# A recommender kernel on one core: bounded gathers over a pre-filled buffer in block 0, and a dense part with another tile order, an interleaved second layer and a row-wise last layer

## The chip, the cores and the metric

One core of one Trainium2 chip runs the whole program, inputs in HBM and a [512] vector of f32 as output. The metric is the time of one execution in microseconds (us). Engines are named PE (TensorE), ACT (ScalarE), DVE (VectorE), POOL (GpSimd) and SP (SyncE).

## The reference

B = 512 users, a history of L = 200 items each, embeddings of E = 64, tables of V = 12500 rows. Ids are drawn up to about 100000 in most columns, and a lookup beyond the table takes its last row, so about seven of eight lookups give row 12499.

```python
target_video = item_g[:, 0]
hist_emb = item_emb[0][hist_ids]                        # [512, 200, 64]
attn_in = concat([q, hist_emb, q - hist_emb, q * hist_emb])
score = mlp3(attn_in, A1, a1, A2, a2, A3, a3)           # 256 -> 256 -> 128 -> 1, relu
w = softmax(where(mask <= 0, -1e9, score)) * mask; w = w / max(w.sum(-1), 1e-6)
hist_att = (w[..., None] * hist_emb).sum(1)
author_pool = mean_pool(item_emb[1][author_ids], mask)
tag_pool = mean_pool(item_emb[7][tag_ids], mask)
base = concat([18 category embeddings, u_num, i_num, c_num, hist_att,
               author_pool, tag_pool, target_video * hist_att, target_video - hist_att])  # 1664
xl = base
for k in range(3): xl = base * (xl * cross_w[k]).sum(-1) + cross_b[k] + xl
deep = mlp3(base, D1, d1, D2, d2, D3, d3)               # 1664 -> 512 -> 256 -> 256
out = concat([xl, deep]) @ Wh + bh
```

## The kernel before, in words

Each engine has a program written out by hand, and semaphores join them.

**History part.** The 512 users go in 16 blocks (NBLK) of 2 x 16. A block has 25 chunks (CH) of 128 rows and two halves: POOL gathers one chunk and half by one indirect DMA (`gather`, L414; block loop L425 to L441), 50 per block, 800 in all, into the one buffer `emb`. From the second block on, every fourth chunk waits until PE has transposed the group of four chunks that stood there (L430). PE works eight steps a block (`steps`, L611): two users' first attention layer (L536), counts for the pooled tables (L548), second layer (L573), scores (L582), the spread of the softmax weights (L598), the transposes of one group of chunks (L524), and, every second block, a pooling product of 98 matmuls (L558); ACT does relus and copies, DVE weights, one-hots, softmax and the weighted sums. SP loads masks and moves scores (L370).

**The last row.** Since most lookups hit one row, a copy of table 0 in HBM, `spare`, has 128 more rows, each a copy of the last one, and partition p clamps its ids to V-1+p (`cap`). The copy is ten DMAs on ACT's queue (L799 to L805), after ACT's small loads (L778 to L796). In block 0 the first C0 = 12 chunks are gathered from the table itself, with ids clamped to V-1 (L1018); before chunk 12 POOL waits for `copied` (L433).

**Tables.** Two tables are split into three bf16 parts in SBUF, by ACT (L811, L817) and DVE (L1096, L1103), from seven slices and one tag slice that SP loads (L338 to L362), three slots in turn. The first table (`parts[0]`) is needed until the fourth pooling product (pl_ok = Q = 4), the second (`parts[1]`) until the eighth, the last (pl_ok = 8).

**Dense part.** `base` and the first KE = 5 tiles of D1 (`D1e`, loaded at L445 by POOL, after pl_ok = 4 and all history gathers) lie in the first table's place; the other 8 tiles of D1 (`D1l`), D2, D3 and a broadcast part of Wh lie in the second's, and are loaded by SP after pl_ok = 8 (L389 to L393): the late loads, `ld_late`. POOL gathers 17 category fields, 4 gathers each, two fields to a tile of 128 features (L446 to L451). PE walks the 13 tiles in the order ORDER (L305; KNUM = 9, KATT = 10, KPOOL = 11, KMIX = 12): `base_tile` transposes a tile (L695), ACT copies it (L965), `deep1` multiplies it into the four accumulators of the first layer (L706), `cross` gives the cross sums (L713). The loop (L726 to L745) is

```python
for n in range(1, KT):
    if ORDER[n] >= KE:
        pe.wait_ge(ld_late, 64)
    if ORDER[n] == KATT: ...
    elif n < KT - 1:
        base_tile(ORDER[n])
        if n >= 3 and m < PB // 2: spread(NBLK - 1, m, BWB) ...
        deep1(ORDER[n - 1])
```

Last come the twelve cross products, the last tile, its layer, the second layer (L757) with the sums of the cross part between its two halves (L762), and the last layer as 8 products with one column (L768), an addition, a transpose (L771), a copy and the output's DMA (L395).

## Time and profile before

| | |
|---|---|
| median of 3 runs | 1141.02 us (1139.97 to 1141.79) |
| the profiled execution | 1144.84 us, span 1143.0 us |
| busy: PE / ACT / DVE / POOL | 1048.8 / 755.0 / 622.0 / 850.0 us |
| POOL's indirect DMAs | 776 + 24 into emb, 68 into base, 4 into tv |
| mean granted PE clock | 0.971 |

Times in the profile are us from the start of the span. Busy time says how long an engine worked, not whether anything waited for it; the waits say who was late; the chain follows the last instruction back to what released it. A DMA of POOL counts as busy while its descriptors are made, not while its data moves.

### The profile page before, as it was taken

Reading aid. Unit: us, or ns where it says so; the run is one execution under the profiler, and the core shown is the slowest. Engines: PE = TensorE matmul, PEld = TensorE weight load, DVE = VectorE, ACT = ScalarE, POOL = GpSimd, SP = SyncE. Lnnn points to the kernel's source line nnn. Section 1 sums busy time; section 2 is a strip of 40 time slices with the busy share of each in tenths; the row PEclk is TensorE's granted clock in tenths of the full one; section 3 lists DMA queues with packets and bytes.
Section 4 is the critical chain, followed back from the end, with each engine's and each line's share of the span. In section 5 each row is a group of like instructions: output and inputs, shape, how many; then the busy total and the mean of one; then the engine's idle time right before and its main releaser. Section 6 shows DMA issues by size and latency. Waiting matters only on the chain.

```text
span 1143.0 us, 24230 instructions
## 1 busy us (share of the span) xinstructions
PE 1048.8 (92%) x7362; PEld 706.1 (62%) x7362; DVE 622.0 (54%) x1756; ACT 755.0 (66%) x1812; POOL 850.0 (74%) x883
## 2 busy tenths in 40 slices
PE   2349999999999999999999999999999999999798
PEld 1236667666676667666766577656766676657443
DVE  6155664666556663766465545656365646555311
ACT  1468886788658884888577666767478758766111
POOL 7687777777777777777777777777777777777771
PEclk9879999999999999999999899999999999989899
DMA  9851111111111111111111111111111111115631
GB/s 169 82 138 24 27 29 29 44 29 46 29 46 26 45 29 45 29 44 29 28 29 28 29 30 28 29 29 28 31 28 28 29 29 29 28 27 73 133 26 8
DMA packets 52448, 47.57 MB, mean 42 GB/s; under 512 B 19233, under 2 KB 36866, under 8 KB 52178
## 3 DMA queue, kind: packets, MB, share of 16 engines
q0 software_dynamic: 28240, 29.94, 15.4%
q1 hardware_dynamic: 21562, 12.57, 4.3%
q10 hardware_dynamic: 2504, 3.33, 1.0%
q8 instruction: 69, 1.13, 0.4%
q14 instruction: 73, 0.60, 0.2%
HBM read 45.37 MB, written 3.23 MB: 43 GB/s over the span
## 4 chain that ended last, share of the span: by engine, by line
POOL 40%; PE 35%; issue 14%; DMA 6%; ACT 3%; ACTq 1%; DVE 1%; POOLq 0%; SPq 0%; DVEq 0%
POOL emb L415 37%; PE ps L573 12%; PE ps L536 6%; PE ps L548 6%; DMA embT<-in_L_rec_item_emb 5%; PE ps L706 3%; POOL parts L415 3%; PE ps L558 2%; PE ps L582 2%; PE ps L524 2%; PE ps L598 1%; ACT h L853 1%; ACT idT L834 1%; PE ps L757 1%; DMA Wn<-in_L_rec_bc 0%
## 5 line engine op out<-in xcount | busy, mean ns | idle before, releaser
L415 POOL DMA_INDIRECT emb<-spare,istage x776 | 751.7, 969 | 240.8 <-issue 234.8
L573 PE MATMUL ps<-h,A2s 128*128 128x400 f32 x1024 | 410.2, 524 | 7.5 <-ACT h L870 6.4
L853 ACT ACTIVATE h<-ps,qbias 128x200 f32<-128x200 f32 x1024 | 353.7, 433 | 77.6 <-PE ps L536 77.6
L1132 DVE TENSOR_TENSOR oh_lo<-ps,idT 100x1024 bf16<-100x1024 bf16 x256 | 176.4, 689 | 240.2 <-PE ps L548 231.6
L573 PEld LDWEIGHTS ps<-h,A2s 128*128 128x128 f32 x1024 | 180.1, 196 | 106.0 <-issue 23.3
L548 PEld LDWEIGHTS ps<-oh_hi,oh_lo 100*128 100x128 bf16 x2048 | 180.7, 130 | 92.7 <-issue 78.9
L548 PE MATMUL ps<-oh_hi,oh_lo 100*128 100x98 bf16 x2048 | 218.3, 286 | 16.3 <-ACT cnt L863 16.0
L536 PE MATMUL ps<-embT,wq 64*128 64x200 f32 x2048 | 215.9, 349 | 10.3 <-issue 9.3
L870 ACT ACTIVATE h<-ps,vecT 128x400 f32<-128x400 f32 x256 | 153.8, 601 | 85.6 <-PE ps L573 85.5
L536 PEld LDWEIGHTS ps<-embT,wq 64*128 64x128 f32 x2048 | 174.5, 191 | 47.7 <-issue 29.8
L863 ACT ACTIVATE cnt<-ps 128x392 bf16<-128x392 f32 x256 | 129.3, 505 | 59.9 <-PE ps L548 51.7
L1132 DVE TENSOR_TENSOR oh_hi<-ps,idT 100x784 bf16<-100x784 bf16 x256 | 141.9, 554 | 0.0
L1123 DVE SCALAR_TENSOR_TENSOR wq<-A1p,qT,ps 128x256 f32<-128x256 f32 x256 | 115.0, 476 | 49.3 <-PE ps L536 44.1
L1186 DVE CUSTOM_DVE_ANT_0 junk<-ps,embT 128x200 bf16<-128x200 f32 x256 | 83.0, 362 | 77.0 <-PE ps L598 77.0
L524 PE MATMUL ps<-ident,emb 128*128 128x128 f32 x400 | 71.5, 291 | 21.4 <-DMA emb<-in_L_rec_item_emb,istage 11.2
L524 PEld LDWEIGHTS ps<-ident,emb 128*128 128x128 f32 x400 | 46.6, 149 | 66.8 <-issue 42.3
L845 ACT ACTIVATE embT<-ps 128x512 f32<-128x512 f32 (+1 forms) x112 | 61.5, 549 | 13.0 <-PE ps L524 13.0
L558 PEld LDWEIGHTS ps<-parts,cnt 128*128 128x128 bf16 x784 | 64.9, 98 | 4.9 <-issue 4.1
L558 PE MATMUL ps<-parts,cnt 128*128 128x192 bf16 x784 | 66.0, 246 | 1.1 <-ACT cnt L863 1.1
L881 ACT ACTIVATE srow<-ps,a3c 128x400 f32<-128x400 f32 x64 | 38.0, 595 | 32.5 <-PE ps L582 32.5
L582 PE MATMUL ps<-h,A3s 128*32 128x400 f32 x512 | 56.8, 516 | 0.5
L706 PE MATMUL ps<-cnt,parts 128*128 128x512 f32 x104 | 48.9, 617 | 1.2 <-ACT cnt L965 1.2
(167 smaller groups left out, 501.5 us busy)
## 6 DMA issues: line engine op xcount, KB each, us to landing
emb<-spare,istage POOLq DMA_INDIRECT x776, 2.4
spare<-in_L_rec_item_emb ACTq DMA_DIRECT2D x8, 384.0 KB, 11.8
embT<-in_L_rec_item_emb SPq DMA_DIRECT2D x6, 448.0 KB, 22.1
cnt<-in_L_rec_item_emb SPq DMA_DIRECT2D x6, 448.0 KB
Sc<-srow SPq DMA_DIRECT2D x128, 3.1 KB
parts<-in_L_rec_D SPq DMA_DIRECT2D x1, 2048.0 KB, 11.9
parts<-in_L_rec_D POOLq DMA_DIRECT2D x1, 1280.0 KB, 6.7
parts<-in_L_rec_A SPq DMA_DIRECT2D x2, 256.0 KB, 6.7
```

The costliest lines, as they stand in the source:

```text
L415: pool.indirect_dma_start(out=dst, out_offset=None, in_=table, in_offset=bass.IndirectOffsetOnAxis(ap=idx, axis=0)).then_inc(done, 16)
L524: i = nc.tensor.transpose(ps[:, BTR, P * n:P * n + P], emb[:, c, :], ident[:, :])
L536: i = mm(ps[:, BZ1 + 2 * (j % 2) + h, L * m:L * m + L], wq[E * h:E * h + E, j % 2, P * m:P * m + P], embT[E * h:E * h + E, u, L * j:L * j ...
L548: i = mm(ps[:, BCN, v:VS * NHI:VS], oh_lo[0:LH, j % 2, 2 * v + h, :], oh_hi[0:LH, j % 2, 2 * v + h, :], start=(h == 0), stop=(h == 1))
L558: i = mm(ps[:, bank, 0:3 * E], cnt[:, hi, :], parts[t][:, hi, :], start=(hi == 0), stop=(hi == NHI - 1))
L573: i = mm(z2, A2s[:, c, :], h1[:, j % 2, c, :], start=(c == 0), stop=(c == HK - 1))
L706: i = mm(ps[:, m, :], w[:, P * m:P * m + P], baseT[:, kf, :], start=(n == 0), stop=(n == KT - 1))
L853: i = nc.scalar.activation(h1[:, j % 2, m, L * h:L * h + L], ps[:, BZ1 + 2 * (j % 2) + h, L * m:L * m + L], ACT.Relu, bias=bias)
L863: nc.scalar.activation(cnt[:, :, v0:v0 + VS], ps[:, BCN, 0:VS * NHI].rearrange("p (h v) -> p h v", v=VS), ACT.Copy).then_inc(cn_mv, 1)
L870: nc.scalar.activation(h2[:, j % 4, :], ps[:, BZ2, 0:2 * L], ACT.Relu, bias=vecT[:, R_A2:R_A2 + 1]).then_inc(h2_ok, 1)
L1123: v.scalar_tensor_tensor(out=wq[:, j % 2, :], in0=A1p[:, :], scalar=q, in1=kA1, op0=ALU.mult, op1=ALU.add).then_inc(wq_ok, 1)
L1132: i = v.tensor_tensor(oh[0:LH, j % 2, :, :].rearrange("l v (m d) -> l v m d", d=2), kiota[0:LH, comp, 0:n].rearrange("l (m d) -> l m d", d ...
```

## The change

- Block 0 gathers all its chunks from the table itself with ids clamped to V-1 and a bound of V-2, so that rows with the last index are skipped; ACT has filled `emb` with the last row before (`lrow`, `fill`, `filled`), seven fills of four chunks.
- The copy to `spare` moves from ACT's queue to SP's, between the tag slice and slice 3; POOL waits for it ahead of block 1 in place of chunk 12.
- D1e's load moves from POOL, ahead of the category gathers, to SP, after the score moves of block 8.
- ORDER is (0, 9, 1, 11, 2, 3, 4, 5, 10, 6, 12, 7, 8) in place of (0, 1, 2, 3, 4, 9, 11, 5, 10, 6, 12, 7, 8).
- The last tile is copied in two halves by ACT and DVE; the second layer goes input tile by input tile for both output tiles; the last layer makes two rows of 256 users, with the cross part added by four matmuls, copied by ACT and DVE, and one contiguous output.

Declarations of semaphores and two asserts are left out:

```diff
@@ -107,6 +108,7 @@
         cap = sb("cap", [P, 1])
+        lrow = sb("lrow", [P, 2 * E])
         spare = nc.dram_tensor("spare", [V + P, E], F32).ap()
@@ -188,7 +190,7 @@
         xrow = h2[:, :, :].rearrange("p a b -> p (a b)")[:, 0:B]
-        finT = pen[0:Q, 0:P]
+        frow = h2[:, :, :].rearrange("p a b -> p (a b)")[0:1, B:2 * B]
         tvq = tv[:, :, :].rearrange("p (a b) e -> p b a e", a=2)
@@ -297,12 +304,11 @@
         CROWS = V // (NCOPY * P) * P
-        C0 = 12
         assert 2 * SG * E * NT * 3 <= 2 * NHI * 3 * E and 6 * QL <= (NHI * 3 * E // 2) // NSL * NT
...
         KNUM, KATT, KPOOL, KMIX = F_NUM // P, F_ATT // P, F_POOL // P, F_MUL // P
-        ORDER = (0, 1, 2, 3, 4, KNUM, KPOOL, 5, KATT, 6, KMIX, 7, 8)
+        ORDER = (0, KNUM, 1, KPOOL, 2, 3, 4, 5, KATT, 6, KMIX, 7, 8)
         assert sorted(ORDER) == list(range(KT)) and NCAT == 18
@@ -359,6 +365,13 @@
             load_slices(NSL, NS2)
+            for n in range(NCOPY):
+                r = slice(CROWS * n, CROWS * (n + 1))
+                sp.dma_start(spare[r, :].rearrange("(p b) e -> p (b e)", p=P),
+                             item_emb[0, r, :].rearrange("(p b) e -> p (b e)", p=P)).then_inc(copied, 16)
+            r = slice(CROWS * NCOPY, V)
+            sp.dma_start(spare[r, :], item_emb[0, r, :]).then_inc(copied, 16)
+            sp.dma_start(spare[V:V + P, :], item_emb[0, V - 1:V, :].to_broadcast([P, E])).then_inc(copied, 16)
             load_slices(3, NSL)
@@ -382,7 +395,10 @@
                 move_scores(i + 2, False)
-            with sp.Fori(NT + 2, NBLK) as b:
+            move_scores(2 * Q, False)
+            sp.wait_ge(pl_ok, Q)
+            sp.dma_start(D1e, D1[0:P * KE, :].rearrange("(k p) n -> p k n", p=P)).then_inc(ld_d1e, 16)
+            with sp.Fori(2 * Q + 1, NBLK) as b:
                 move_scores(b, False)
@@ -391,8 +407,8 @@
             sp.dma_start(wh2, Wh[FEAT:, :].rearrange("(a n) o -> a (n o)", a=1).to_broadcast([P, H3])).then_inc(ld_late, 16)
-            sp.wait_ge(finT_ok, 1)
-            sp.dma_start(out.rearrange("(q p) -> q p", p=P), finT).then_inc(out_ok, 16)
+            sp.wait_ge(frow_ok, 2)
+            sp.dma_start(out.rearrange("(a n) -> a n", a=1), frow).then_inc(out_ok, 16)
             sp.wait_ge(out_ok, 16)
@@ -411,6 +427,11 @@
+            def gather_known(dst, idx, done):
+                pool.indirect_dma_start(out=dst, out_offset=None, in_=item_emb[0],
+                                        in_offset=bass.IndirectOffsetOnAxis(ap=idx, axis=0),
+                                        bounds_check=V - 2, oob_is_err=False).then_inc(done, 16)
+
             def gather(dst, table, idx, done):
@@ -429,12 +450,16 @@
                         pool.sem_inc(turns, 1)
-                    if first and c == C0:
-                        pool.wait_ge(copied, 16 * (NCOPY + 2))
+                    if first and c % 4 == 0:
+                        pool.wait_ge(filled, c // 4 + 1)
                     for h in range(2):
-                        gather(emb[:, c, E * h:E * h + E], item_emb[0] if first and c < C0 else spare, istage[:, u, h, c:c + 1], got[c])
+                        if first:
+                            gather_known(emb[:, c, E * h:E * h + E], istage[:, u, h, c:c + 1], got[c])
+                        else:
+                            gather(emb[:, c, E * h:E * h + E], spare, istage[:, u, h, c:c + 1], got[c])
             gather_block(0, 0, True)
+            pool.wait_ge(copied, 16 * (NCOPY + 2))
             with pool.Fori(1, NBLK - 1, 2) as b:
@@ -442,7 +467,6 @@
             pool.wait_ge(cat_ok, 1)
-            pool.dma_start(D1e, D1[0:P * KE, :].rearrange("(k p) n -> p k n", p=P)).then_inc(ld_d1e, 16)
             for f in range(NCAT):
@@ -692,17 +716,22 @@
                 for q in range(Q):
-                    i = nc.tensor.transpose(ps[:, DEEP[n % 2], P * q:P * q + P],
+                    half = n == KT - 1 and q >= Q // 2
+                    i = nc.tensor.transpose(ps[:, BTR if half else DEEP[n % 2], P * q:P * q + P],
                                             base[:, q, P * kf:P * kf + P], ident[:, :])
-                i.then_inc(bT, 1)
-
-            def deep1(kf):
+                    if n == KT - 1 and q == Q // 2 - 1:
+                        i.then_inc(bT, 1)
+                i.then_inc(bT_last if n == KT - 1 else bT, 1)
+
+            def deep1(kf, ms=range(M1)):
                 n = POS[kf]
...
                     pe.wait_ge(ach, 2)
+                if n == KT - 1:
+                    pe.wait_ge(bT_half, 1)
                 w = D1e[:, kf, :] if kf < KE else D1l[:, kf - KE, :]
-                for m in range(M1):
+                for m in ms:
                     i = mm(ps[:, m, :], w[:, P * m:P * m + P], baseT[:, kf, :], start=(n == 0), stop=(n == KT - 1))
@@ -748,31 +777,52 @@
             base_tile(ORDER[-1])
-            deep1(ORDER[-1])
+
+            def deep2(kf):
+                pe.wait_ge(ach, 2 + kf + 1)
+                for m in range(M2):
+                    i = mm(ps[:, DEEP[m], :], D2s[:, kf, P * m:P * m + P], g1[:, kf, :], start=(kf == 0), stop=(kf == M1 - 1))
+                    if kf == M1 - 1:
+                        i.then_inc(pe_e, 1)
+
+            deep1(ORDER[-1], range(M1 - 1))
             cross(ORDER[-1]).then_inc(x_ok, 1)
-            for m in range(M2):
-                for kf in range(M1):
-                    if m == 0:
-                        pe.wait_ge(ach, 2 + kf + 1)
-                    i = mm(ps[:, DEEP[m], :], D2s[:, kf, P * m:P * m + P], g1[:, kf, :], start=(kf == 0), stop=(kf == M1 - 1))
-                i.then_inc(pe_e, 1)
-                if m == 0:
-                    pe.wait_ge(x_mv, 1)
-                    for q in range(Q):
-                        i = mm(ps[:, BWB, 4 * q:4 * q + 4], xrow[:, P * q:P * q + P], xsum[:, :], start=True, stop=True)
-                    i.then_inc(xs_ok, 1)
+            deep2(0)
+            deep1(ORDER[-1], range(M1 - 1, M1))
+            deep2(1)
+            pe.wait_ge(x_mv, 1)
+            for q in range(Q):
+                i = mm(ps[:, BWB, 4 * q:4 * q + 4], xrow[:, P * q:P * q + P], xsum[:, :], start=True, stop=True)
+            i.then_inc(xs_ok, 1)
+            deep2(2)
+            deep2(3)
             pe.wait_ge(v3_ok, M2)
+            pe.wait_ge(ach, 2 + M1 + 1)
+
+            def head(kf, start, stop):
+                for r, bank in enumerate((BTR, BWB)):
+                    if kf == 0 and r == 1:
+                        pe.wait_ge(fin_ok, 1)
+                    i = mm(ps[0:1, bank, 0:HALF], v3[:, kf:kf + 1], g2[:, kf, HALF * r:HALF * r + HALF], start=start, stop=stop)
+                return i
+
+            head(0, True, False)
+            for q in range(Q):
+                mm(ps[0:1, (BTR, BWB)[q // 2], P * (q % 2):P * (q % 2) + P], fin[:, 4, q:q + 1], ident[:, :], start=False, stop=False)
             pe.wait_ge(ach, 2 + M1 + M2)
-            for q in range(Q):
-                for kf in range(M2):
-                    i = mm(ps[:, BTR, q:q + 1], g2[:, kf, P * q:P * q + P], v3[:, kf:kf + 1], start=(kf == 0), stop=(kf == M2 - 1))
-            i.then_inc(pe_e, 1)
-            pe.wait_ge(fin_ok, 1)
-            nc.tensor.transpose(ps[0:Q, BWB, 0:P], fin[:, 11, :], ident[:, :]).then_inc(pe_e, 1)
+            head(1, False, True).then_inc(pe_e, 1)
...
         def _(act):
+
+            for h in range(2):
+                act.dma_start(lrow[:, E * h:E * h + E], item_emb[0, V - 1:V, :].to_broadcast([P, E])).then_inc(ld_lrow, 16)
+
+            def fill(g):
+                c0, c1 = 4 * g, min(4 * g + 4, CH)
+                nc.scalar.activation(emb[:, c0:c1, :], lrow[:, :].unsqueeze(1).to_broadcast([P, c1 - c0, 2 * E]),
+                                     ACT.Copy).then_inc(filled, 1)
@@ -795,14 +845,6 @@
                 col += d
-
-            for n in range(NCOPY):
-                r = slice(CROWS * n, CROWS * (n + 1))
-                act.dma_start(spare[r, :].rearrange("(p b) e -> p (b e)", p=P),
-                              item_emb[0, r, :].rearrange("(p b) e -> p (b e)", p=P)).then_inc(copied, 16)
-            r = slice(CROWS * NCOPY, V)
-            act.dma_start(spare[r, :], item_emb[0, r, :]).then_inc(copied, 16)
-            act.dma_start(spare[V:V + P, :], item_emb[0, V - 1:V, :].to_broadcast([P, E])).then_inc(copied, 16)
@@ -929,6 +971,9 @@
+            act.wait_ge(ld_lrow, 32)
+            for g in range(TG):
+                fill(g)
             act.wait_ge(consts, 5)
@@ -962,7 +1007,8 @@
                 act.wait_ge(bT, n + 1)
-                nc.scalar.activation(baseT[:, kf, :], ps[:, DEEP[n % 2], :], ACT.Copy).then_inc(bT_mv, 1)
+                w = B if n < KT - 1 else HALF
+                nc.scalar.activation(baseT[:, kf, 0:w], ps[:, DEEP[n % 2], 0:w], ACT.Copy).then_inc(bT_mv, 1)
                 if n == 0:
@@ -971,6 +1017,8 @@
                 nc.scalar.activation(g2[:, m, :], ps[:, DEEP[m], :], ACT.Relu, bias=vecT[:, R_D2 + m:R_D2 + m + 1]).then_inc(ach, 1)
+            act.wait_ge(pe_e, 4 + M1 + M2 + 1)
+            nc.scalar.activation(frow[:, HALF:B], ps[0:1, BWB, 0:HALF], ACT.Copy).then_inc(frow_ok, 1)
@@ -1015,8 +1063,7 @@
             dve.wait_ge(setE, 1)
-            v.tensor_scalar(istage[:, 0, :, 0:C0], hidx[:, :, 0:C0], float(V - 1), None, ALU.min)
-            v.tensor_scalar(istage[:, 0, :, C0:CH], hidx[:, :, C0:CH], cap[:, 0:1], None, ALU.min).then_inc(staged, 1)
+            v.tensor_scalar(istage[:, 0, :, :], hidx[:, :, 0:CH], float(V - 1), None, ALU.min).then_inc(staged, 1)
             v.tensor_scalar(istage[:, 1, :, :], hidx[:, :, CH:2 * CH], cap[:, 0:1], None, ALU.min).then_inc(staged, 1)
@@ -1337,6 +1384,8 @@
                                        op1=ALU.add, accum_out=v3[:, kf:kf + 1]).then_inc(v3_ok, 1)
+            dve.wait_ge(bT_last, 1)
+            v.tensor_copy(baseT[:, ORDER[-1], HALF:B], ps[:, BTR, HALF:B]).then_inc(bT_half, 1)
             dve.wait_ge(x_ok, 1)
@@ -1350,11 +1399,9 @@
             link(v.tensor_tensor(f(10), f(9), f(3), ALU.mult))
-            link(v.tensor_scalar(f(4), f(10), kk[:, 2:3], bhc[:, 0:1], ALU.add, ALU.add))
+            v.tensor_scalar(f(4), f(10), kk[:, 2:3], bhc[:, 0:1], ALU.add, ALU.add).then_inc(fin_ok, 1)
             dve.wait_ge(pe_e, 5 + M1 + M2)
-            v.tensor_tensor(f(11), ps[:, BTR, 0:Q], f(4), ALU.add).then_inc(fin_ok, 1)
-            dve.wait_ge(pe_e, 6 + M1 + M2)
-            v.tensor_copy(finT, ps[0:Q, BWB, 0:P]).then_inc(finT_ok, 1)
+            v.tensor_copy(frow[:, 0:HALF], ps[0:1, BTR, 0:HALF]).then_inc(frow_ok, 1)
```

## Rows read from the trace of the kernel before

**Rows 1.** The page: busy time by engine, and the chain that ended last.
```profile
PE 1048.8 (92%) x7362; PEld 706.1 (62%) x7362; DVE 622.0 (54%) x1756; ACT 755.0 (66%) x1812; POOL 850.0 (74%) x883
...
POOL 40%; PE 35%; issue 14%; DMA 6%; ACT 3%; ACTq 1%; DVE 1%; POOLq 0%; SPq 0%; DVEq 0%
```
**Rows 2.** The waits: engine, line <- waited for: us in total, times, longest.
```profile
POOL emb L415 <- issue: 242.1, 794, 0.3
...
ACT parts L811 <- DMA embT<-in_L_rec_item_emb: 26.6, 6, 12.8
...
POOL emb L415 <- DMA spare<-in_L_rec_item_emb: 4.5, 1, 4.5
...
POOL emb L415 <- PE ps L524: 1.5, 5, 0.3
```
**Rows 3.** Windows of the tail: stretch, length, busy us by engine, PEclk, DMA share, GB/s.
```profile
1067.00:1072.60 5.60, 0.00 (x0) 0.00 (x0) 2.11 (x8) 0.00 (x0) 4.36 (x5) 0.82 1.01 219
1072.60:1077.60 5.00, 4.92 (x9) 2.59 (x10) 0.00 (x0) 0.60 (x1) 3.78 (x5) 0.52 1.04 212
...
1079.50:1123.70 44.20, 43.14 (x155) 20.03 (x152) 7.58 (x41) 5.27 (x9) 31.29 (x33) 1.00 0.33 27
```
**Rows 4.** Timeline of the start, POOL and ACT: start, us, engine, line, op.
```profile
10.91 0.96 POOL L415 DMA_INDIRECT emb<-in_L_rec_item_emb,istage  x1 [0.30 <-issue]
...
11.30 0.28 ACTq L796 DMA_DIRECT2D Wn<-in_L_rec_bc  x1
...
23.45 1.28 ACT L934 ACT_TABLE_LOAD   x1 [23.45 <-DVE h L994]
```
**Rows 5.** Timeline of PE, last block.
```profile
1003.11 0.47 PE L524 MATMUL ps<-ident,emb 128*128 128x128 f32 x1 [2.18 <-DMA emb<-spare,istage]
```
**Rows 6.** Timeline of the tail, all engines.
```profile
1034.48 0.92 POOL L445 DMA_DIRECT2D parts<-in_L_rec_D  x1
...
1061.79 1.07 PE L695 MATMUL ps<-ident,parts 128*128 128x128 f32 x8
...
1063.69 2.54 SPq L393 DMA_DIRECT2D parts<-in_L_rec_Wh  x1
...
1072.68 1.09 PE L695 MATMUL ps<-ident,parts 128*128 128x128 f32 x4 [5.87 <-DMA parts<-in_L_rec_user_emb,cat_x]
...
1073.56 5.53 PE L706 MATMUL ps<-cnt,parts 128*128 128x512 f32 x8
...
1078.93 0.60 PE L695 MATMUL ps<-ident,parts 128*128 128x128 f32 x4
...
1079.36 0.34 PE L598 MATMUL ps<-wpart,sel 96*128 96x200 bf16 x2
...
1079.54 3.62 PE L706 MATMUL ps<-cnt,parts 128*128 128x512 f32 x8
...
1119.68 0.95 POOL L415 DMA_INDIRECT parts<-in_L_rec_ctx_emb,cat_x  x1 [0.30 <-issue]
...
1123.71 0.66 PE L695 MATMUL ps<-ident,parts 128*128 128x128 f32 x4
...
1137.72 0.69 ACT L973 ACTIVATE h<-ps,vecT 128x512 f32<-128x512 f32 x1 [3.64 <-PE ps L757]
...
1141.41 0.30 SPq L395 DMA_DIRECT2D out<-wts  x1
```
**Rows 7.** DMA issues: out<-in, queue, count, KB each, median us to landing (page, start, tail).
```profile
spare<-in_L_rec_item_emb ACTq DMA_DIRECT2D x8, 384.0 KB, 11.8
...
emb<-in_L_rec_item_emb,istage POOLq DMA_INDIRECT x24, 18.7
...
parts<-in_L_rec_D POOLq DMA_DIRECT2D x1, 1280.0 KB, 6.7
...
parts<-in_L_rec_ctx_emb,cat_x POOLq DMA_INDIRECT x16, 3.5
...
parts<-in_L_rec_Wh SPq DMA_DIRECT2D x1, 128.0 KB, 15.9
```

More of the change, by code:

```diff
@@ L64, in recommender @@
     assert 2 * E == P and PB * L == CH * P and NBLK % 2 == 0 and VS * PB * NBLK == 2 * B
+    assert M1 == 4 and M2 == 2
     assert HK == 2 and MID == P and FEAT == KT * P and H3 == H2
@@ L225, in recommender @@
         copied = sem("copied")
+        ld_lrow = sem("ld_lrow")
+        filled = sem("filled")
         setT = sem("setT")
@@ L272, in recommender @@
         fin_ok = sem("fin_ok")
-        finT_ok = sem("finT_ok")
+        frow_ok = sem("frow_ok")
+        bT_half = sem("bT_half")
+        bT_last = sem("bT_last")
         bT = sem("bT")
@@ L291, in recommender @@
         NT = NSL - 1
+        assert NT + 2 == 2 * Q
         half1 = lambda n: max(2 * n, 1)
```

## The prediction

> **What bounds the kernel now.** I read the page first: TensorE is busy for 1048.8 us, 92% of the span, yet the chain that ended last gives GpSimd (POOL) 40% and TensorE 35% [rows 1]. Two engines are close to being the bound, so the question is which one waits. The waits of POOL settle it [rows 2]: 242.1 us of its idle time is the 0.3 us between two gathers ("issue"), once it waited 4.5 us for the copy `spare`, and 1.5 us in all for TensorE. A gather is 0.95 us [rows 4], so 1.25 us from start to start, and POOL issues the 800 history gathers back to back. TensorE is the one that waits: at 1003.11, in the last block but for its beginning, it stood 2.18 us for a gather's data [rows 5]. So up to the end of the history part the time is POOL's: whatever moves its gathers moves that end, and whatever only lets TensorE begin earlier does not.
>
> After 1062 the roles change. The windows [rows 3] show TensorE with nothing to do from 1067.0 to 1072.6, its granted clock at 0.52 of full speed (about 1.2 GHz) in the next five microseconds, and 43.1 of 44.2 us busy from 1079.5 to 1123.7. That dense tail is TensorE's own work, in the order of ORDER, with the 68 category gathers just ahead of it: the last begins at 1119.68 and a gather of this kind lands 3.5 us later [rows 6, 7], at 1123.2; TensorE transposes that tile at 1123.71.
>
> **Start of POOL.** Block 0 now waits for `filled`. ScalarE's last DMA issue ahead of the copies ends at 11.58; two more issues stand ahead of it, taken at that one's 0.28 us each; the table load is 1.28 us; the fill is priced as a relu of the same 128x512 shape, 0.69 us [rows 4, 6]. 11.58 + 0.6 + 1.3 + 0.7 = 14.2, so the first history gather starts at some 14.2 in place of 10.91: 3.3 us lost. The other six fills come every 0.7 us against 10 us for eight gathers, so they cost nothing. Won: the 4.5 us wait at chunk 12 [rows 2]. The 10 copies move to SP, behind three table slices, the tag ids and the tag slot, and ahead of slices 3 to 6. They are first needed by gather 51, at 14.2 + 50 x 1.25 = 77; issued by SP at some 20 to 35 and landing 11.8 us later as they did on ScalarE's queue [rows 7], they are there by 50. Slices 3 to 6 stand behind them, but those waited for free slots and for block 0 anyway. If this cover were gone, POOL would wait at 77 for what is late. The min over all of `istage` replaces two, 0.2 us on DVE, hidden behind the gathers of `tv`.
>
> **The bounded gather.** No row shows one. About seven of eight of its indices are skipped. Nearest below is a plain DMA issued by POOL with no index list, 0.92 us [rows 6]; above, one more instruction's step on POOL, the 0.3 us that lie between two of them [rows 2]. Over 50 gathers that is -1 to +15 us. I take no difference, because the plain DMA, with no index at all, is within 0.03 us of a gather with 128 of them: the instruction looks like a fixed cost. Net for POOL: -4.5 + 3.3 = **-1.2 us**, and the end of the history part follows it.
>
> The cost of the repeated last row goes away in block 0: the first 24 gathers landed 18.7 us after issue [rows 7], and ScalarE waited 26.6 us in all for table slices behind them, once 12.8 [rows 2]. I cost this at nothing, since POOL never waited for what TensorE did then.
>
> **D1e from POOL to SP.** It takes 0.92 us off POOL ahead of the category gathers; that is worth nothing if TensorE comes to the last tile late, which it does (below). On SP 1280 KB go out in block 9; the mask of the next block and its score moves stand behind them, 6.7 us at most [rows 7], and SP waits for ScalarE's scores for longer than that between two moves.
>
> **The new tile order.** This is the step that decides. The loop over ORDER, which the diff leaves alone, waits for all four late loads (`ld_late` at 64) as soon as ORDER[n] is 5 or more (KE is 5), ahead of that tile's transposes and of the layer of the tile before. In the old order that was n = 5, when the loads had landed. In the new one tile 9 (KNUM) stands at n = 1. The loads cannot start earlier: they overwrite the second table and wait for the last pooling product. The last one is issued at 1063.69 and lands 15.9 us later [rows 6, 7], at 1079.6. So TensorE does tile 0's transposes at 1061.8 and then stands for 17 us.
>
> At 1079.54 of the old trace TensorE had four tiles transposed, two tiles' first layer done and one spread out, and began the third tile's layer. From there to the last tile's transposes it took 44.17 us with hardly a wait. The changed kernel has at 1079.6 one tile transposed. It owes in addition two first layers, 2 x 3.62 = 7.24; three tiles' transposes, 3 x 0.60 = 1.8; one spread, 0.34; and a cold start, the first layer after the old idle time being 5.53 against 3.62, 1.91 us [rows 6]. Sum: **+11.3 us**, the last tile being transposed at 1135.0 instead of 1123.7, long after its gather landed. What the new order was to win, the 5.9 us idle before 1072.68, is lost in the longer one.
>
> **Behind the last tile.** It is copied in two halves by two engines: about -0.2 us. The interleaved second layer has the same matmuls, 8 plus 4 for the cross sums, and in the old trace they ran with no gap, so 0. The last layer: the last relu begins at 1137.72, and the output is issued at 1141.41 [rows 6]. New, the first half of the last layer runs beside that relu: from 1137.7, 2 matmuls of 256 columns (0.45 each, half of a 512-column one of 3.62 / 4), four of 128 (0.23), again 2 of 256, then a copy of some 0.4: 1140.8, so -0.6. Together **-0.8 us** (between 0 and -1.3).
>
> **Sum.** -1.2 + 11.3 - 0.8 = +9.3 us. The profiled execution took 1144.84 us (span 1143.0), 3.8 above the median 1141.02 of the runs; it would become 1154.1, and the median **1150.3**.
>
> **Rivals.**
> - *The bounded gather is dearer.* At the upper bound, 0.3 us each, POOL ends 15 us later and everything behind it: 1165. For it: a compare per index has to be done somewhere. Against: nothing in POOL's rows depends on what is gathered. 0.12.
> - *The loads land early.* With fewer things beside them they could be there when the old TensorE was released, 1072.68. That takes 6.9 us off: 1143.4. Against it: the engines were busy for a share of 1.01 at 219 GB/s from 1067.0 to 1072.6 [rows 3], and the gathers with the repeated row are still there. The Trainium skill, "DMA: Bandwidth & Descriptors", section "Anatomy of one DMA - SWDGE (gpsimd) path", fits a DMA issued from GpSimd as 2.0 us plus bytes over 436 GB/s; the four loads, 2944 KB, would then be there after some 9 us, at 1071, and the time would be 1142 (an estimate). The trace of before disagrees: 15.9 us for the last. 0.07.
> - *TensorE's start counts after all* (the other side). ScalarE's waits for the slices, 12.8 to 26.6 us, stand at the start of TensorE's work. Were the end of the history part set by TensorE, they would be won: 1150.3 + 1.2 less 12.8 to 26.6 is 1139 to 1125, 1132 in the middle. It decides only if TensorE no longer waits for gathers in the last blocks; the wait at 1003.11 and POOL's 1.5 us speak against it. 0.06. With it goes a bounded gather shorter by over 0.2 us, which alone would give 10 us and more: 0.04.
> - *The order brings what it says*, that is the wait at n = 1 does not bind: then tiles 9 and 11 fill the idle time and the last gather decides: it lands at 1123.2 - 1.2 - 0.9 = 1121.1, the tile follows 2.6 us earlier than at 1123.71, with -0.8 behind it: 1138. The code speaks against it. 0.03.
>
> **Numbers.** The forecast's own chance is 0.68 (1146 to 1154). A measurement of this kernel can tell about 0.2%, 2.3 us, from no change. Faster by more: 0.06 + 0.04 x 0.6 + part of the last = 0.09. Within it: 0.05, from the early loads, the last rival and the shorter gather. Slower: 0.86. The range takes in the forecast with its bounds (tail -0.7, loads at the rate of the 1280 KB one, 6.7 us, so 2 us earlier: 1147), and some of both neighbours: 1144.5 to 1159.
>
> **What would show it.** Right: TensorE idle for about 17 us behind four transposes at the start of the tail, ended by the load of Wh, granted clock near 0.5 after it, the last tile transposed some 55 us after that; POOL's first history gather near 14.2 and none waiting for `spare`; ScalarE's waits for table slices far below 26.6 us; no gain in the gathers' pace. Wrong: bounded gathers off 0.95 us; the last history gather off 1032.3 by over 2 us; an idle time before the second tile under 12 us; or a last block in which TensorE never waits for a gather.

## The result and the profile after

The changed kernel takes 1155.16 us, the median of four runs (1152.68 to 1158.49), against 1141.08 for the kernel before on the same chip: a ratio of 1.0117, 95% interval 1.0084 to 1.0150. A second comparison on another chip, below, gave 1.0099. So it is slower, by 1.0 to 1.2%. The profiled execution took 1152.68 us (span 1150.8), 7.8 us more than the profiled execution of before.

Lines have moved: history gathers L415 are now L431 (block 0) and L436, transposes of a tile L695 are L720, the first layer L706 is L735, the second L757 is L784, the last L768 is L806.

The page of the changed kernel, with the rows that answer to [rows 1]: busy time, the chain, and the gathers of block 0 with busy us, mean ns of one, and idle time ahead of them:

```profile
PE 1051.5 (91%) x7361; PEld 706.2 (61%) x7361; DVE 622.0 (54%) x1755; ACT 759.3 (66%) x1820; POOL 848.7 (74%) x882
...
PE 43%; POOL 38%; issue 13%; DMA 2%; ACT 1%; ACTq 1%; POOLq 0%; SPq 0%; DVE 0%
...
L431 POOL DMA_INDIRECT emb<-in_L_rec_item_emb,istage x50 | 60.3, 1205 | 19.2 <-issue 14.9
...
emb<-in_L_rec_item_emb,istage POOLq DMA_INDIRECT x50, 3.4
```

TensorE and POOL are busy for about as long as before (+2.7 and -1.3 us), so neither got more work. The time is in a wait. The waits of the changed kernel, against [rows 2]:

```profile
ACT parts L853 <- DMA embT<-in_L_rec_item_emb: 4.8, 3, 2.9
...
POOL emb L431 <- ACT emb L824: 4.3, 1, 4.3
...
PE ps L548 <- DMA emb<-spare,istage: 26.0, 21, 2.7
```

ScalarE's waits for table slices went from 26.6 to 4.8 us, and the wait for `spare` is gone. A wait for the first fill, 4.3 us, stands in its place. TensorE still waits for gathers, 26.0 us in all, so POOL is still the bound of the history part. The timeline of the start:

```profile
12.39 0.28 ACTq L846 DMA_DIRECT2D Wn<-in_L_rec_bc  x1
12.70 1.28 ACT L824 ACT_TABLE_LOAD   x1 [12.70 <-issue]
13.99 2.19 ACT L824 ACTIVATE emb<-lrow 128x512 f32<-128x512 f32 x4
15.42 1.02 POOL L431 DMA_INDIRECT emb<-in_L_rec_item_emb,istage  x1 [4.30 <-ACT emb L824]
```

And the timeline of the tail, against [rows 6]:

```profile
1033.35 0.94 POOL L436 DMA_INDIRECT emb<-spare,istage  x1 [0.30 <-issue]
...
1061.72 0.64 PE L720 MATMUL ps<-ident,parts 128*128 128x128 f32 x4
...
1063.63 2.28 SPq L409 DMA_DIRECT2D parts<-in_L_rec_Wh  x1
...
1078.09 1.11 PE L720 MATMUL ps<-ident,parts 128*128 128x128 f32 x4 [15.73 <-DMA parts<-in_L_rec_Wh]
...
1079.00 4.68 PE L735 MATMUL ps<-cnt,parts 128*128 128x512 f32 x8
...
1132.16 0.66 PE L720 MATMUL ps<-ident,parts 128*128 128x128 f32 x4
...
1149.28 0.27 SPq L411 DMA_DIRECT2D out<-h  x1
```

The last history gather is where it was (1033.54 before). That agreement is of one execution: in four others with the same start it began at 1033.4, 1033.7, 1035.5 and 1036.1. TensorE transposes one tile at 1061.72 and then stands for 15.7 us, for Wh, the last of the four late loads. The last tile comes at 1132.16 instead of 1123.71: +8.45. From there to the output's DMA are 17.12 us instead of 17.70: -0.58. Together +7.9, the difference of the two spans. The windows of the tail, columns as in [rows 3] (busy us of PE, PEld, DVE, ACT, POOL):

```profile
1062.00:1078.00 16.00, 0.36 (x4) 0.12 (x2) 4.29 (x18) 1.54 (x5) 12.28 (x13) 0.57 0.91 214
1078.00:1083.00 5.00, 4.91 (x11) 2.68 (x12) 0.00 (x0) 0.60 (x1) 3.78 (x5) 0.68 0.33 33
1083.00:1132.20 49.20, 48.00 (x173) 22.70 (x171) 7.58 (x41) 5.86 (x10) 27.66 (x30) 1.00 0.26 21
```

An idle TensorE, then five microseconds in which the granted clock averages 0.68, then 49.2 us with 48.0 of them busy at full clock. Nothing in the last row waits for POOL; its gathers ended at 1119.5.

### The profile page after: what moved, and what is told of

Read it like the earlier page. It is cut to its first block, busy times and chain, and to the rows that moved or that the text cites. A ratio compares the mean times of both kernels' runs of the same rounds, so it can differ in the third digit from the quotient of the medians.

```text
span 1150.8 us, 24278 instructions
## 1 busy us (share of the span) xinstructions
PE 1051.5 (91%) x7361; PEld 706.2 (61%) x7361; DVE 622.0 (54%) x1755; ACT 759.3 (66%) x1820; POOL 848.7 (74%) x882
## 3 DMA queue, kind: packets, MB, share of 16 engines
q1 hardware_dynamic: 22644, 17.12, 5.3%
## 4 chain that ended last, share of the span: by engine, by line
PE 43%; POOL 38%; issue 13%; DMA 2%; ACT 1%; ACTq 1%; POOLq 0%; SPq 0%; DVE 0%
POOL emb L436 34%; PE ps L597 14%; PE ps L560 7%; PE ps L572 7%; POOL emb L431 5%; PE ps L735 4%; PE ps L582 4%; PE ps L606 2%; PE ps L548 2%; PE ps L622 1%; DMA parts<-in_L_rec_Wh 1%; DMA emb<-spare,istage 1%; ACT idT L876 1%; PE ps L784 1%; PE ps L720 0%
## 5 line engine op out<-in xcount | busy, mean ns | idle before, releaser
L436 POOL DMA_INDIRECT emb<-spare,istage x750 | 715.1, 953 | 228.6 <-issue 227.3
L548 PE MATMUL ps<-ident,emb 128*128 128x128 f32 x400 | 74.5, 295 | 26.1 <-DMA emb<-spare,istage 26.0
L548 PEld LDWEIGHTS ps<-ident,emb 128*128 128x128 f32 x400 | 47.6, 151 | 73.5 <-issue 42.0
L431 POOL DMA_INDIRECT emb<-in_L_rec_item_emb,istage x50 | 60.3, 1205 | 19.2 <-issue 14.9
## 6 DMA issues: line engine op xcount, KB each, us to landing
parts<-in_L_rec_D SPq DMA_DIRECT2D x1, 2048.0 KB, 11.3
```

Source lines behind the costliest of these rows:

```text
L431: pool.indirect_dma_start(out=dst, out_offset=None, in_=item_emb[0], in_offset=bass.IndirectOffsetOnAxis(ap=idx, axis=0), bounds_check=V - ...
L436: pool.indirect_dma_start(out=dst, out_offset=None, in_=table, in_offset=bass.IndirectOffsetOnAxis(ap=idx, axis=0)).then_inc(done, 16)
L548: i = nc.tensor.transpose(ps[:, BTR, P * n:P * n + P], emb[:, c, :], ident[:, :])
```

## The experiments

Twelve kernels ran on three chips, one of them the changed kernel again. The kernel before had medians of 1144.68, 1145.5 and 1144.9 us there; ratios are to it on the same chip, with 95% intervals. Single executions of one kernel differ by several us (1141 to 1159 for the kernel before), so single profiles are read for where time lies, and ratios for how much.

### The order, undone and alone

**The changed kernel again**, unedited, as the measure for the others of this chip.

> The changed kernel once more, unedited, as the anchor for the others. Its profiled run was 7.8 us of span above the kernel before, the medians 14.1 us apart. If the tail is all that the change costs, the medians here are 8 to 11 us apart; if something else costs 4 us in most runs that the one profile did not have, they are 12 to 16 us apart.

1155.85 us, ratio 1.0099 (1.0081 to 1.0117). TensorE waited 16.4 us for Wh, and the last tile came 10.5 us later than in the kernel before, where the first execution had 8.5:

```profile
1079.65 6.03 PE L735 MATMUL ps<-cnt,parts 128*128 128x512 f32 x8
...
1134.17 0.66 PE L720 MATMUL ps<-ident,parts 128*128 128x128 f32 x4
```

**The old order in the changed kernel.**

```diff
-ORDER = (0, KNUM, 1, KPOOL, 2, 3, 4, 5, KATT, 6, KMIX, 7, 8)
+ORDER = (0, 1, 2, 3, 4, KNUM, KPOOL, 5, KATT, 6, KMIX, 7, 8)
```

> The changed kernel with the old tile order and nothing else undone. Theory (the late loads are waited for at n = 1): TensorE has no 15.7 us wait for the load of Wh, the last tile is transposed at about 1123.6, and the time is 0.7 us below the kernel before (1140.4). Rival (block 0 or the copies on SP cost the rest): still 3 to 6 us above the kernel before.

1144.86 us, ratio 1.0003 (0.9991 to 1.0016): all the rest of the change together is worth nothing that can be measured. Its timeline at the start of the dense part:

```profile
1064.51 1.07 PE L720 MATMUL ps<-ident,parts 128*128 128x128 f32 x8
1065.82 3.70 PE L735 MATMUL ps<-cnt,parts 128*128 128x512 f32 x8 [0.25 <-ACT cnt L1011]
...
1074.85 1.09 PE L720 MATMUL ps<-ident,parts 128*128 128x128 f32 x4 [5.33 <-DMA parts<-in_L_rec_user_emb,cat_x]
```

Two tiles are transposed and one layer is done ahead of the idle time, which a category gather ends, as in the kernel before.

**The new order alone in the kernel before**, the same line exchanged the other way.

> The kernel before with the new tile order and nothing else. Theory: TensorE waits some 16 us for the late loads behind the first tile, the last tile is transposed 10.6 us later than in the kernel before, 1151.6 us. Rival (the wait is costly only together with the other parts): under 1146.

1154.93 us, ratio 1.0111 (1.0076 to 1.0146), 10.2 us over the median of before. The order alone makes all of the loss. Its timeline:

```profile
1061.58 0.63 PE L695 MATMUL ps<-ident,parts 128*128 128x128 f32 x4
...
1079.65 1.11 PE L695 MATMUL ps<-ident,parts 128*128 128x128 f32 x4 [17.43 <-DMA parts<-in_L_rec_Wh]
...
1133.72 0.66 PE L695 MATMUL ps<-ident,parts 128*128 128x128 f32 x4
```

**The new order without its wait.** The early load holds the first five tiles of the order instead of tiles 0 to 4, in three DMAs.

```diff
-                if ORDER[n] >= KE:
-                    pe.wait_ge(ld_late, 64)
+                if n == KE:
+                    pe.wait_ge(ld_late, 96)
```

> The changed kernel with the new order kept, but the five tiles of D1 that are loaded early are the first five of that order (0, 9, 1, 11, 2), so that the late loads are waited for at n = 5 as before. Theory (it is the wait, not the order): no idle time over 3 us in the tail before tile 5, the category gathers become the bound, last tile transposed near 1122.3, 1139 us, 2 us below the kernel before. Rival (the order itself costs, for instance by a wait for the numeric or the pooled tile): 5 us or more above.

1144.96 us, ratio 0.9993 (0.9972 to 1.0014). The loss is gone, and the order gives nothing in return: the idle time does not go away, it moves later. The timeline:

```profile
1102.79 0.63 PE L733 MATMUL ps<-ident,parts 128*128 128x128 f32 x4 [1.90 <-DMA parts<-in_L_rec_item_emb,cat_x]
...
1113.16 1.09 PE L733 MATMUL ps<-ident,parts 128*128 128x128 f32 x4 [2.44 <-DMA parts<-in_L_rec_ctx_emb,cat_x]
...
1124.94 0.66 PE L733 MATMUL ps<-ident,parts 128*128 128x128 f32 x4
```

TensorE is ahead now, and waits twice for POOL's category gathers. The last wait, at 1113.16, is for those of tile 7. Behind it stand 11.8 us of TensorE's own work, two first layers and the twelve cross products, up to the last tile at 1124.94. The last tile's own gathers do not hold it up: the last of them starts at 1118.77 and lands some 3.7 us later. The 2 us that the theory expected to win did not come.

**A shorter wait in its old place.** At n = 1 TensorE waits for D1l only, which has a semaphore of its own; D2, D3 and Wh are waited for behind the last tile's layer.

```diff
-                if ORDER[n] >= KE:
-                    pe.wait_ge(ld_late, 64)
+                if n == 1:
+                    pe.wait_ge(ld_d1l, 16)
```

> The changed kernel with its new order, where TensorE waits at n = 1 for the 2048 KB of D1 alone, issued first, and for the other three late loads only behind the last tile. Theory (the cost is the wait itself): the wait ends when that load lands, 11.3 us after its issue instead of 14.4 us after the issue of Wh's 1.6 us later, so 4 to 5 us earlier, and the time is 4 to 5 us below the changed kernel. Rival (the wait is mostly hidden, or DMA queues finish together): within 1 us of the changed kernel.

1150.71 us, ratio 1.0042 (1.0014 to 1.0071), about 0.6% less than the changed kernel. Its profiled execution was a long one (1156.6 us), yet the wait is shorter from the load's issue on:

```profile
1067.06 0.40 SPq L406 DMA_DIRECT2D parts<-in_L_rec_D  x1
...
1080.94 1.11 PE L720 MATMUL ps<-ident,parts 128*128 128x128 f32 x4 [13.52 <-DMA parts<-in_L_rec_D]
```

13.9 us from D1l's issue to TensorE's release, where the changed kernel took 16.1 (1062.00 to 1078.09). The load landed later than expected (11.3 us), and the profile shows a wait that is 2.2 us shorter, while the medians lie some 6 us below the changed kernel (by the ratios, on another chip). So a shorter wait costs less, and even this form of it costs; that the one profile does not show all of the 6 us is left open.

### What bounds the history part

**Fewer gathers.** With the old order, one of the 50 gathers is left out in every block but the first: half a chunk of history rows; 15 x 128 of the 102400 history rows keep older values.

```diff
-                    for h in range(2):
+                    for h in range(1 if c == CH - 1 and not first else 2):
```

> The changed kernel with the old tile order, which leaves out one of the 50 gathers of every block but the first (the second half of chunk 24 keeps old rows, so the attention of some users is computed on them). 15 gathers less, 1.25 us each, are 18.8 us. Theory (POOL is the bound of the history part): the last history gather and the end move by 15 to 19 us, until TensorE's own pace binds. Rival (TensorE is within a few us of the bound, its waits for gathers being only slack): 5 us or less.

1127.1 us, ratio 0.9814 (0.9756 to 0.9872), 18.4 us below the kernel before, against 15 x 1.25 = 18.8 for the gathers' own time. The last history gather starts at 1016.2, and TensorE's waits for gathers fall from 28.3 us (the changed kernel with the old order) to 17.6. So the end follows POOL one for one, at least this far.

**Fills ahead of the small loads.** Old order; ScalarE fills `emb` before it issues its many small DMAs.

```diff
+            act.wait_ge(ld_lrow, 32)
+            for g in range(TG):
+                fill(g)
...
-            act.wait_ge(ld_lrow, 32)
-            for g in range(TG):
-                fill(g)
             act.wait_ge(consts, 5)
```

> The changed kernel with the old tile order, and ScalarE's seven fills moved ahead of its last nine small loads. Theory (the gathers of POOL set the end of the history part, and block 0 is no gain because POOL begins 4.3 us late): the first history gather starts at about 11.2 in place of 15.4, the last one 4.2 us earlier than in the same kernel with the fills at their place, and the time is 0.4% below the kernel before. Rival (TensorE sets it): unchanged, within 0.1%.

1143.05 us, ratio 0.9968 (0.9941 to 0.9996). First gather at 12.34, 3.1 us earlier than in the changed kernel, but block 1 begins at 89.9, only 1.0 us earlier than there (90.92) and 2.1 earlier than in the one with the old order (91.98): the view of `emb` on POOL gives

```profile
L436 POOL DMA_INDIRECT emb<-spare,istage x750: 940/944/1825, 89.9 to 1032.7; - x188
L431 POOL DMA_INDIRECT emb<-in_L_rec_item_emb,istage x50: 992/997/2969, 12.3 to 88.6; - x50
```

(ns min/median/max, first and last start). The mean of block 0's gathers is 1247 ns instead of the changed kernel's 1205: 2 us went to gathers that stretch, of which more below. The last gather began at 1032.7, 0.6 us and 3.4 us earlier than in those two executions.

**Both: early fills, the new order, its own five tiles early.**

> The early fills together with the new tile order whose first five tiles are the ones loaded early. Theory (in that order the category gathers are the bound of the tail, so it follows POOL): also 0.4% below the kernel before, no better than the old order by over 1 us. Rival (the new order gives its own gain when the wait is away): 0.6% below or more.

1142.9 us, ratio 0.9954 (0.9927 to 0.9982), the fastest version here that leaves nothing out, below both kernels. It cannot be told from the one with the old order. TensorE waited 1.63 and 3.51 us for category gathers in its tail.

### The start: what the bound and the fills are worth

**Block 0 straight from the table.** Old order, no fills, no bound; nothing is left out of the computation.

```diff
-                            gather_known(emb[:, c, E * h:E * h + E], istage[:, u, h, c:c + 1], got[c])
+                            gather(emb[:, c, E * h:E * h + E], item_emb[0], istage[:, u, h, c:c + 1], got[c])
```

> The changed kernel with the old tile order, no fills and no bound: block 0 gathers all its chunks from the table itself, repeated last row included, and waits for no copy. The theory (the history part is POOL's, and how late block 0's data lands is worth nothing): the first gather starts near 11.1 as before, no wait of 4.5 at chunk 12, 0.95 us a gather, so the last history gather starts at 1033.5 - 4.5 = 1029.0 and the time is 3.7 us below that of the version with early fills (median 1143.05), near 1139.4, or 5 below the kernel before. Rival (the landing counts): with all 50 gathers of block 0 on the repeated row, 18.7 us or more behind their issue, TensorE begins so late that POOL must wait for its transposes in blocks 1 and 2; then POOL shows waits for TensorE of 3 us or more in place of 1.2 to 1.5 and the gain is 2 us or less.

1155.5 us, ratio 1.0087 (1.0053 to 1.0122): neither the gain of 5 us nor the rival's small one, but a loss. POOL's start was as expected (first gather at 11.0), and still the last history gather began at 1050.7, not 1029.0 (in an execution of 1163.14 us, 7.6 above the median):

```profile
75.57 0.94 POOL L436 DMA_INDIRECT emb<-in_L_rec_item_emb,istage  x1 [0.30 <-issue]
99.89 0.94 POOL L436 DMA_INDIRECT emb<-spare,istage  x1 [23.38 <-issue]
```

Block 0's last gather starts at 75.6 and block 1's first at 99.9: POOL stood still for 23.4 us. The profile names no releaser. The code waits there for `copied`, the next block's ids and the transposes of chunks 0 to 3; these were done at 34, and the last copy landed near 99. So it is the wait for `spare` that has come back, of which the prediction said: "If this cover were gone, POOL would wait at 77 for what is late." The eight big copies landed 20.5 us after their issue (median), the last one 31.2. TensorE was as late: it had nothing to do from 60 to 100 us and stood 51.6 us for ScalarE, which stood 54.1 for a table slice that SP issued behind the ten copies. POOL's waits for TensorE are 3.4 us in eleven pieces of 0.3, the rival's sign by its letter. Which of the two delays set the end is not separated here: the chain that ended last gives TensorE 66% and POOL 14%, and both go back to the same late DMAs.

**The same with the new order** and its five tiles early.

> As the last one (no fills, no bound, block 0 from the table itself), but with the new tile order and the first five tiles of it in the early load, so that nothing waits for the late loads before the sixth tile. Theory: the order brings nothing, as the category gathers behind POOL's history part set the last tile: the same time within 1 us, near 1139.4. Rival (order helps once POOL is earlier): over 2 us less than the version with the old order.

1160.16 us, ratio 1.0118 (1.0069 to 1.0167). The order does not help here either. In its profiled execution (1153.29 us) POOL stood 8.9 us between block 0 and block 1 and 14.3 us in all for TensorE's transposes, and the last history gather began at 1043.3. So both waits are there, and how they share the delay differs between executions.

**Early fills, only the bound dropped.**

> The version with the old tile order and the fills moved ahead of the small loads, its gathers of block 0 without the bound (the fills stay, and are written over). The bound's own price on POOL: 0.05 us for each of 50 gathers gives 2.5 us, so the last history gather starts at 1032.7 - 2.5 = 1030.2 and the time is 2.5 below 1143.05. Rival (the skipped rows pay for the bound by early landings): the last gather stays at 1032.7 or comes later, and POOL or TensorE shows the wait that does it.

1154.69 us, ratio 1.0077 (1.0048 to 1.0106), 11.6 us over the version that differs from it by the bound alone (which ran on another chip; by the ratios it is 1.1%). The gathers did get shorter, and that did not matter. Rows of its views of `emb`, its waits, its timeline and its page:

```profile
L436 POOL DMA_INDIRECT emb<-spare,istage x750: 939/944/2968, 80.7 to 1039.0; - x188
L436 POOL DMA_INDIRECT emb<-in_L_rec_item_emb,istage x50: 940/944/3307, 12.3 to 77.6; - x50
...
  PE ps L548: 11.5, 13
```
```profile
ACT parts L856 <- DMA embT<-in_L_rec_item_emb: 48.2, 3, 34.2
...
PE ps L548 <- DMA emb<-in_L_rec_item_emb,istage: 5.5, 2, 4.0
```
```profile
101.10 3.04 PE L597 MATMUL ps<-h,A2s 128*128 128x400 f32 x4 [11.45 <-ACT h L915]
...
1071.01 1.07 PE L720 MATMUL ps<-ident,parts 128*128 128x128 f32 x8
```
```profile
PE 55%; POOL 24%; issue 9%; DMA 5%; SPq 3%; ACT 3%; ACTq 1%; DVE 0%; POOLq 0%
...
embT<-in_L_rec_item_emb SPq DMA_DIRECT2D x6, 448.0 KB, 13.5
...
emb<-in_L_rec_item_emb,istage POOLq DMA_INDIRECT x50, 20.9
```

Read them from the bottom. A gather that reads the repeated row lands 20.9 us after issue instead of 4.0, and the table slices beside it after 13.5 instead of 4.0. ScalarE stands 48.2 us for slices, and TensorE's second group of second-layer products comes at 101.1 instead of 52.9 with the bound. POOL issued block 1 from 80.7 on, 9.2 us earlier than with the bound (89.9), after some 2 us of waiting, by the code for `copied`, and then waited 11.5 us for TensorE's transposes. Some 8 us more of block 1 went to gathers that stretch, which with the bound do so in block 0. So block 2 began 6.1 us later (160.4 against 154.3). In the rest of the history part the roles are exchanged: TensorE waited for gathers 5.5 us in all, all of it in block 0, instead of 28.4, and the chain that ended last gives it 55% and POOL 24%, with the bound 32% and 47%. TensorE came to the dense part 7.0 us later (1071.01 against 1064.06): it is its late start that sets the end.

One thing stands beside the row itself. In this version, as in the two before it and in the changed kernel, ten copies to `spare` stand on SP's queue ahead of slices 3 to 6. Without the bound their issue took from 26.4 to 55.5 us, with it from 23.5 to 31.6, and slice 3 was issued at 55.5 instead of 43.9. The kernel before has the copies on ACT's queue. No run had block 0's 50 unbounded gathers and the copies on ACT's queue, so how much of the 10 us hangs on where the copies stand is open.

**The new end alone, in the kernel before.** The last tile's two copies, the interleaved second layer, the row-wise last layer and the contiguous output.

> The kernel before with only the last tile's two copies, the interleaved second layer, the row-wise last layer and the contiguous output; start, block 0, loads and tile order are the old ones. Theory: 17.1 us from the last tile's transposes to the issue of the output in place of 17.7, so -0.6 us in the profile and nothing that the medians can tell (ratio 0.9995, anything from 0.997 to 1.002). Rival: the rewritten end is worth over 2 us alone, and something else of the change took that back.

1144.94 us, ratio 1.0011 (0.9983 to 1.0039), nothing that can be told. Its profile shows the small gain, 17.12 us between these rows against 17.70 before:

```profile
1124.48 0.66 PE L699 MATMUL ps<-ident,parts 128*128 128x128 f32 x4
...
1141.60 0.28 SPq L398 DMA_DIRECT2D out<-h  x1
```

## Why the prediction came out as it did

**The tile order** was the step that decided, by the mechanism named: the wait for all late loads at n = 1. Two experiments hold it from both sides (order undone: 1.0003; order alone: 1.0111), and a third shows that it is the wait and not the order (0.9993). The size was off: the prediction had +11.3 for it, and the last tile came 8.5 us later in the first profile. Wh landed 14.5 us after its issue, not 15.9: TensorE was released at 1078.1, not 1079.6, which is 1.5 us. The first layer after the idle time took 4.68 us, 1.06 over a warm one, where 1.91 was taken from [rows 6]: 0.85 us. The remaining 0.5 us lie within the sum's small terms. The cold start was the weakest of them: its granted clock was 0.68 over five microseconds, not near 0.5 as expected, and in the second execution of the changed kernel that layer took 6.03 us, TensorE was released at 1078.7 and the last tile came 10.5 us later. So the term was too dear by 0.8 to 2.8 us, depending on the execution.

**POOL's start** was mis-sized: -1.2 predicted, -0.2 measured at the last history gather, and -0.1 to +2.6 in the four other executions with this start. The first gather came at 15.42, not 14.2, so it lost 4.5 us against 10.91, as much as the wait for `spare` had cost. ScalarE's small DMAs ended at 12.67 instead of 12.2, and POOL began 0.8 us after the first fill (13.99 to 14.62) ended, for which the sum had nothing. **The bounded gather** was taken at no difference; it is 0.999 us in the median against 0.947, some 2.5 us for 50, inside its bounds, though "off 0.95 us" was named as a sign of being wrong. The trace shows where the lost time went: block 1 began at 90.92 instead of 86.19, 4.7 us late (2.5 from the bound, the rest from gathers that stretched in block 0), and by gather 501 only 0.3 us were left of it (659.17 against 658.90). Between the two, fewer gathers stretched than before, probably because the table slices came earlier and DVE's work on them with them; no run took that apart.

**The repeated row**, costed at nothing, gave nothing: ScalarE's waits fell by 21.8 us and the history part ended no earlier. But the reason given, that POOL never waited for TensorE, holds only with a reserve. Part of that reserve are TensorE's waits for gathers. In the kernel before they are

```profile
PE ps L524 <- DMA emb<-in_L_rec_item_emb,istage: 11.2, 4, 3.2
PE ps L524 <- DMA emb<-spare,istage: 10.2, 8, 2.2
...
73.51 1.61 PE L573 MATMUL ps<-h,A2s 128*128 128x400 f32 x4 [1.59 <-ACT h L870]
```

The 11.2 us lie in block 0, ahead of 53 us; the 10.2 us come later and can be spent by a later start. When block 0 read the repeated row 50 times instead of 24, with the copies on SP's queue, TensorE's second group of second-layer products came about 28 us later than in the kernel before (101.1 against 73.5), and the first tile of the dense part 9.2 us later (1071.0 against 1061.8), with the time about 10 us up. Of the 18 us between, 10.2 are the waits for gathers; what gave the rest is not shown. In the version that read the table in block 0 with no fills the same slow DMAs also held up `spare`, and POOL stood 23.4 us for it. The rival that TensorE's start counts was wrong for an earlier start and true for a later one.

**D1e's move** was taken as worth nothing; the first category gather came 1.11 us earlier (1034.60 against 1035.71), and the last tile gained nothing by it. **Behind the last tile** -0.8 was predicted and -0.58 measured. **The order brings what it says** was refuted in two ways: the wait at n = 1 binds, and with it removed the last tile came 1.2 us later than in the old profile (1124.94), where this rival had it 2.6 us earlier. It let the last gather decide; what decided was tile 7's gathers, at 1113.16, and 11.8 us of TensorE's work behind them.

**The loads land early** was refuted: it took 16.1 us from the first load's issue to TensorE's release, at 214 GB/s over the window, with POOL's gathers beside them. The Trainium skill, "DMA: Bandwidth & Descriptors", section "Anatomy of one DMA — SWDGE (gpsimd) path", fits one DMA issued from GpSimd as 2.0 us plus bytes over 436 GB/s, some 9 us for the 2944 KB (an estimate). These are four loads issued by SyncE, and the trace is far from that figure.

**The sum** was +9.3 us, with the start 1.0 and the end 0.2 too favourable and the order 2.8 too dear; the profiled executions differ by 7.8, the medians of the first comparison by 14.1, of the second by 11.2. In the first comparison the medians lie above the profiles' difference because the profiled execution of before was itself 3.8 us above its median, and the changed one 2.5 below its own. So the median of 1155.2 us came 4.9 above the forecast of 1150.3. With 23 executions of the kernel before the order alone is worth 10.2 us and all of the change 11.2, so the +9.3 is 1 to 2 us short. That the terms summed to within 1.5 us of the first profile's 7.8 is in part luck: the order was too dear where the start was too cheap.

## What to carry to other kernels

A semaphore that stands for several loads is waited for by the first step that needs any of them, so before an order is changed, look at which waits the loop places by position or by threshold, and move the data with the order. An order that fills an idle time gains only if the producer behind it, here POOL's category gathers, ends earlier too. A cost that is hidden has a reserve. Part of it can be read in the waits of the engine that hides it, counting only those that come after the delay: here 10.2 of the 21.4 us. When loads are moved to another queue, ask too what stands behind them there, and who will wait for them if they become slow.

## What the runs showed of the hardware

A DMA gather in which most indices name one row lands late and delays plain loads beside it: medians of 18.7 us (24 such gathers) and 20.9 us (50) against 2.5 to 4.0 when that row is skipped by the bound, and 13.5 against 4.0 for the table slices. The bound also leaves out seven of eight reads. That it is the repeated row and not the number of reads is supported by the gathers from `spare`, which read as many rows, most of them copies of the last one, a different copy for each partition, and landed in 2.4 us (median); but those ran later, with fewer loads beside them. It costs the issuing engine nothing: 0.944 us of POOL either way. The skipped rows do not shorten the instruction, and the bound adds 0.05 us.

Gathers stretch beside some operations of DVE. The timeline of the changed kernel:

```profile
60.84 1.08 DVE L1143 TENSOR_TENSOR embT<-embT,parts 128x896 f32<-128x896 f32 x1
60.88 2.91 POOL L431 DMA_INDIRECT emb<-in_L_rec_item_emb,istage  x1 [0.30 <-issue]
61.84 1.08 DVE L1150 TENSOR_TENSOR parts<-embT,parts 128x896 bf16<-128x896 f32 x1
...
64.09 1.00 POOL L431 DMA_INDIRECT emb<-in_L_rec_item_emb,istage  x1 [0.30 <-issue]
```

A gather of 1.0 us takes 2.91 while two operations of DVE with both inputs in SBUF run back to back. In the whole trace 11 gathers lie beside these table-splitting operations for over 0.3 us and take 1.83 us in the mean; the 41 gathers of the first 92 us that have none beside them take 1.03. Twelve of the 21 gathers over 1.25 us have none of these operations beside them, so they are not the only cause. Whatever the cause, it is where most of the rest went when 3.1 us won at the start were 1.0 us by block 1, as the means of block 0's gathers show it, 1205 and 1247 ns.
